# A relational graph layer: the bias product with 128-row weights shared by four graphs

## The edit

The weights of the bias product become a tile of 128 rows that the four graphs of a group share: it holds the degree row and the min(degree, 1) row of each of the four, one row of ones, each set again 32 rows further on, and zeros elsewhere. To pick the graph, the moving side is one of four bias tiles, multiplied by a mask of that graph's rows. The degrees come from VectorE's sums as columns of `degree_cols`; one matmul of 128 columns with the identity turns them into rows, in step 2 (was: a pass of 512 columns in step 3), and ScalarE copies those out. The table that is loaded first grows from 194 to 388 columns.

```diff
-KB = 64
 LOW = 32
+D_DEG, D_ANY, D_ONE = 0, G, 2 * G
 
 
 C_ID = 0
 C_SEL = C_ID + P
-C_LIM = C_SEL + KB
-C_END = C_LIM + 2
+C_COL = C_SEL + P
+C_MASK = C_COL + P
+C_END = C_MASK + G
...
-        t[[B_R, B_RR], C_SEL + m] = 1.0
-
-        t[B_SELF, C_SEL + m + 1] = 1.0
-        t[[B_ADJ, B_REV], C_SEL + m + 2] = 1.0
-
-        t[m, C_LIM:C_LIM + 2] = 0.0, N
-        t[m + 1, C_LIM:C_LIM + 2] = 1.0, 1.0
-        t[m + 2, C_LIM:C_LIM + 2] = 0.0, 1.0
+        for j in range(G):
+            t[[B_R, B_RR], C_SEL + m + D_DEG + j] = 1.0
+            t[[B_ADJ, B_REV], C_SEL + m + D_ANY + j] = 1.0
+            t[[m + D_DEG + j, m + D_ANY + j, m + D_ONE], C_MASK + j] = 1.0
+        t[B_SELF, C_SEL + m + D_ONE] = 1.0
+
+        t[:, C_COL + m + D_ONE] = 1.0
...
-        factors = [sb(f"factors{s}", [KB, G, N], fp32r) for s in range(2)]
+        degree_cols = [sb(f"degree_cols{s}", [P, P], fp32r) for s in range(2)]
+        factors = [sb(f"factors{s}", [P, N], fp32r) for s in range(2)]
+        deg_min1 = [sb(f"deg_min1{s}", [P, G]) for s in range(2)]
...
-            def degree_rows(of):
-
-                wait(pe, cast_done, of.group())
+            def factor_rows(of):
+
+                wait(pe, cols_done, 2 * of.group())
                 wait(pe, factors_done, of.group(-1))
-                nc.tensor.matmul(ps_deg[:, :], ones_r[:, :], a_r[of.gslot][:, :, :],
-                                 start=True, stop=True).then_inc(deg_row_done, 1)
+                nc.tensor.matmul(ps_factors[:, 0:N], degree_cols[of.gslot][:, :], ident_r[:, :],
+                                 start=True, stop=True).then_inc(factors_summed, 1)
 
             def bias_product(of):
 
                 if of.j == 0:
                     wait(pe, factors_done, of.group())
-                nc.tensor.matmul(ps_s[of.slot][:, 0:H], factors[of.gslot][:, of.j, :], bias_rhs[:, :],
+                nc.tensor.matmul(ps_s[of.slot][:, 0:H], factors[of.gslot][:, :], bias_of_graph[of.j][:, :],
                                  start=False, stop=True).then_inc(s_done, 1)
...
-                    wait(pe, bias_ready, 2)
+                    wait(pe, bias_ready, G)
                     bias_product(at + -2)
                     bias_product(at + -1)
                 if at.is_graph(1):
-                    degree_rows(at + -1)
+                    factor_rows(at + -1)
...
-                if at.j == 3 and at.group_exists(1):
-                    degree_rows(at + 1)
+                if at.j == 2 and at.group_exists(1):
+                    factor_rows(at + 2)
...
+            def keep_factors(of):
+
+                wait(act, factors_summed, of.group())
+                wait(act, s_done, of.graphs(-1 - G - of.j))
+                nc.scalar.copy(factors[of.gslot][:, :], ps_factors[:, 0:N]).then_inc(factors_done, 1)
...
+                    keep_factors(at + 2)
                 if at.is_graph(1):
+                    keep_factors(at + -1)
...
+            nc.vector.tensor_copy(ident_r[:, :], ident).then_inc(consts_ready, 1)
+            for s in range(2):
+                nc.vector.tensor_copy(degree_cols[s][:, :], tab[:, C_COL:C_COL + P]).then_inc(consts_ready, 1)
...
             def bias_side():
 
                 dve.wait_ge(bias_hi_done, 1)
-                nc.vector.tensor_copy(bias_rhs[0:LOW, :], bias_all[0:LOW, :].bitcast(fp32)).then_inc(bias_ready, 1)
-                nc.vector.tensor_tensor(bias_rhs[LOW:KB, :], ps_c[1][LOW:KB, 0:H], bias_all[LOW:KB, :].bitcast(fp32),
-                                        ALU.subtract).then_inc(bias_ready, 1)
+                low = slice(LOW, 2 * LOW)
+                nc.vector.tensor_copy(bias_parts[:, :], bias_all[:, :].bitcast(fp32)).then_inc(bias_split, 1)
+                dve.wait_ge(bias_split, 1)
+                nc.vector.tensor_tensor(bias_parts[low, :], ps_c[1][low, 0:H], bias_all[low, :].bitcast(fp32),
+                                        ALU.subtract).then_inc(bias_split, 1)
+                dve.wait_ge(bias_split, 2)
+                for j in range(G):
+                    nc.vector.tensor_scalar(bias_of_graph[j][:, :], bias_parts[:, :], tab[:, C_MASK + j:C_MASK + j + 1],
+                                            None, ALU.mult).then_inc(bias_ready, 1)
+
+            def degree_columns(of):
+
+                s = of.gslot
+                if of.is_graph(0):
+                    wait(dve, consts_ready, 6)
+                wait(dve, deg_done, of.group())
+                wait(dve, factors_summed, of.group(-2))
+
+                def columns(first):
+                    return degree_cols[s][:, 0:2 * LOW].rearrange("p (m c) -> p m c", c=LOW)[:, :, first:first + G]
+
+                sums = deg[s][:, :].unsqueeze(1).to_broadcast([P, 2, G])
+                nc.vector.tensor_copy(columns(D_DEG), sums).then_inc(cols_done, 1)
+                nc.vector.tensor_scalar(columns(D_ANY), sums, 1.0, None, ALU.min).then_inc(cols_done, 1)
 
             def degree_sums(of):
 
                 s = of.gslot
                 wait(dve, adj_loaded[s], of.transfers())
+                wait(dve, cols_done, 2 * of.group(-2))
+                wait(dve, deg_max_done, of.group(-2))
                 nc.vector.tensor_reduce(deg[s][:, :], adj_in[s][:, :, :], AX.X, ALU.add).then_inc(deg_done, 1)
 
-            def degree_factors(of):
+            def inverse_degrees(of):
 
                 s = of.gslot
-                wait(dve, deg_row_done, of.group())
-                wait(dve, s_done, of.graphs(-1 - G - of.j))
-                nc.vector.tensor_scalar(factors[s][:, :, :], ps_deg[0:KB, :].rearrange("p (j n) -> p j n", j=G),
-                                        tab[0:KB, C_LIM:C_LIM + 1], tab[0:KB, C_LIM + 1:C_LIM + 2],
-                                        ALU.max, ALU.min).then_inc(factors_done, 1)
                 wait(dve, deg_done, of.group())
-                nc.vector.tensor_scalar(deg[s][:, :], deg[s][:, :], 1.0, None, ALU.max).then_inc(deg_max_done, 1)
+                nc.vector.tensor_scalar(deg_min1[s][:, :], deg[s][:, :], 1.0, None, ALU.max).then_inc(deg_max_done, 1)
                 wait(dve, deg_max_done, of.group())
-                nc.vector.reciprocal(inv_deg[s][:, :], deg[s][:, :]).then_inc(inv_deg_done, 1)
+                nc.vector.reciprocal(inv_deg[s][:, :], deg_min1[s][:, :]).then_inc(inv_deg_done, 1)
...
+                    degree_columns(at + (G - 1))
```

More of the change, by code:

```diff
@@ L104, in graph_layer @@
         rel = sb("rel", [R, R_END])
-        e_sel = sb("e_sel", [R, 2, KB])
+        ident_r = sb("ident_r", [P, P], fp32r)
+        e_sel = sb("e_sel", [R, 2, P])
         biases = sb("biases", [5, H])
-        bias_all = sb("bias_all", [KB, H], fp32r)
-        bias_rhs = sb("bias_rhs", [KB, H], fp32r)
+        bias_all = sb("bias_all", [P, H], fp32r)
+        bias_parts = sb("bias_parts", [P, H])
+        bias_of_graph = [sb(f"bias_of_graph{j}", [P, H], fp32r) for j in range(G)]
         x_in = [sb(f"x_in{s}", [P, G, HC * N]) for s in range(2)]
@@ L162, in graph_layer @@
         banks = [ctx.enter_context(nc.psum_tensor(f"bank{i}", [P, 512], fp32)) for i in range(8)]
-        ps_deg = banks[0]
+        ps_factors = banks[0]
+        ps_flag = banks[0]
         ps_z = banks[2:4]
@@ L187, in graph_layer @@
         bias_hi_done = sem("bias_hi_done")
+        bias_split = sem("bias_split")
         bias_ready = sem("bias_ready")
+        cols_done = sem("cols_done")
         x_hi_done = sem("x_hi_done")
@@ L203, in graph_layer @@
         odd_summed = sem("odd_summed")
-        deg_row_done = sem("deg_row_done")
+        factors_summed = sem("factors_summed")
         factors_done = sem("factors_done")
@@ L379, in neighbour_product @@
             def neighbour_product(of):
+                if of.j == 0:
+                    wait(pe, cast_done, of.group())
                 wait(pe, z_hi_done, of.graphs())
@@ L384, in neighbour_product @@
                 if of.is_graph(0):
-                    wait(pe, consts_ready, 3)
+                    wait(pe, consts_ready, 6)
                 a = a_r[of.gslot][:, of.j, :]
@@ L451, in step @@
                     pe.wait_ge(rel_in, 32)
-                    bias_bank = ps_c[1][0:KB, 0:H]
+                    bias_bank = ps_c[1][:, 0:H]
                     nc.tensor.matmul(bias_bank, e_sel[:, 0, :], rel[:, R_WR:R_WR + H], start=True, stop=False)
                     nc.tensor.matmul(bias_bank, e_sel[:, 1, :], rel[:, R_WRR:R_WRR + H], start=False, stop=False)
-                    nc.tensor.matmul(bias_bank, tab[0:5, C_SEL:C_SEL + KB], biases[:, :],
+                    nc.tensor.matmul(bias_bank, tab[0:5, C_SEL:C_SEL + P], biases[:, :],
                                      start=False, stop=True).then_inc(bias_summed, 1)
-                if at.j == 3 and at.group_exists(1):
-                    degree_rows(at + 1)
+                if at.j == 2 and at.group_exists(1):
+                    factor_rows(at + 2)
                 if not at.is_graph(0) and not at.is_graph(1):
@@ L469, in _ @@
```

(24 more changed lines are left out.)

## The program it belongs to

```python
deg = adj.sum(-1)                                   # rdeg the same with the transposed adj
ctx = adj @ (x @ Wadj.T + badj) / where(deg > 0, deg, 1)
ctx += radj @ (x @ Wrev.T + brev) / where(rdeg > 0, rdeg, 1)
ctx += x @ Wself.T + bself
agg = einsum('bij,bijr->bir', adj, E[rels])          # rels = adj here, so row 1 of E
rel = agg @ Wr.T + br * deg[..., None]
...                                                 # the same for the reversed relation, with Wrr and brr
out = layernorm(x + ctx + rel)                      # over the 384 features
```

## Where the time went without the edit

| what | value |
|---|---|
| device time, median of 3 | 287.19 us |
| profiled execution: its span (its device time is within the three above, 286.95 to 287.38 us) | 285.4 us |
| TensorE matmul busy | 274.8 us (96% of the span), 1378 passes |
| VectorE / ScalarE busy | 207.1 us (73%) / 142.6 us (50%) |
| granted TensorE clock, 100 to 166 us | 1.00 |
| bias passes (L418), 64 rows, 384 columns | x64, mean 433 ns |
| degree passes (L411), 512 columns | x16, mean 392 ns |
| low neighbour products (L389) | one starts at 133.04 us, the second graph's at 20.57 us |
| HBM traffic | 111 GB/s over the span |

### Its profile

The page is one execution under the profiler, slowest core; times in us unless marked ns, Lnnn a source line. Parts: engine busy times, 40 slices in busy tenths (PEclk is TensorE's granted clock), DMA queues, the critical chain, the costliest instruction groups (busy, mean ns, idle before and its releaser), DMA issues.

```text
span 285.4 us, 4952 instructions
## 1 busy us (share of the span) xinstructions
PE 274.8 (96%) x1378; PEld 238.7 (84%) x1378; DVE 207.1 (73%) x694; ACT 142.6 (50%) x297; POOL 0.2 (0%) x4
## 2 busy tenths in 40 slices
PE   7899999999999999999999999999999999999980
PEld 5768898888889888988988898898889889888960
DVE  2869777877777786877778777777868777787774
ACT  3443555546445554644555464455546445554542
POOL 0000000000000000000000000000000000000000
PEclk9999999999999999999999999999999999999996
DMA  6934030615425061432606143250624326030306
GB/s 197 358 100 149 1 110 1 194 66 149 110 84 173 0 189 68 147 110 83 174 0 195 62 147 110 88 169 0 180 77 147 110 86 172 0 110 3 110 1 224
DMA packets 27030, 31.81 MB, mean 111 GB/s; under 512 B 1030, under 2 KB 26891, under 8 KB 27019
## 3 DMA queue, kind: packets, MB, share of 16 engines
q1 hardware_dynamic: 27018, 31.67, 35.8%
HBM read 19.09 MB, written 12.58 MB: 111 GB/s over the span
## 4 chain that ended last, share of the span: by engine, by line
PE 93%; DVE 2%; DMA 2%; SPq 1%; issue 1%; ACT 0%; ACTq 0%
PE bank L374 74%; PE bank L418 8%; PE bank L387 5%; PE bank L389 4%; DMA w_self<-WselfT 2%; PE bank L411 1%; DVE stats L793 0%; SPq L297 0%; PE bank L453 0%; PE bank L455 0%; ACT y_out L533 0%; DVE t_sum L785 0%; PE bank L454 0%; ACT self_hi L521 0%; DVE odd_scratch L763 0%
## 5 line engine op out<-in xcount | busy, mean ns | idle before, releaser
L515 ACT CAST x_hi<-x_in 128x384 fp32r<-128x384 f32 x64 | 32.8, 512 | 108.2 <-PE bank L418 106.5
L785 DVE SCALAR_TENSOR_TENSOR t_sum<-bank,inv_deg,s_sb 128x384 f32<-128x384 f32 x64 | 39.5, 617 | 52.2 <-PE bank L389 49.9
L374 PE MATMUL bank<-nb_hi,x_hi 128*128 128x384 f32 x192 | 51.0, 373 | 0.0
L533 ACT ACTIVATE y_out<-t_sum,shift,rstd 128x384 f32<-128x384 f32 x63 | 44.4, 710 | 5.3 <-DVE shift L827 3.4
L374 PE MATMUL bank<-self_hi,x_hi 128*128 128x384 f32 x192 | 44.5, 338 | 1.1 <-ACT self_hi L521 1.1
L374 PE MATMUL bank<-self_lo,x_hi 128*128 128x384 f32 x192 | 44.1, 337 | 0.0
L374 PE MATMUL bank<-nb_lo,x_hi 128*128 128x384 f32 x192 | 43.9, 337 | 0.0
L374 PE MATMUL bank<-self_hi,x_lo 128*128 128x384 f32 x192 | 43.7, 336 | 0.0
L374 PE MATMUL bank<-nb_hi,x_lo 128*128 128x384 f32 x192 | 43.7, 336 | 0.0
L691 DVE TENSOR_TENSOR x_lo<-x_in,x_hi 128x384 fp32r<-128x384 f32 x64 | 35.5, 555 | 9.9 <-ACT x_hi L515 9.5
L374 PEld LDWEIGHTS bank<-nb_hi,x_hi 128*128 128x128 f32 x192 | 30.7, 188 | 12.1 <-issue 11.7
(11 more groups left out here) (62 smaller groups left out, 193.5 us busy)
## 6 DMA issues: line engine op xcount, KB each, us to landing
x_in<-x_t SPq DMA_DIRECT2D x15, 768.0 KB, 4.5
out<-y_out SPq DMA_DIRECT2D x15, 768.0 KB, 3.9
adj_in<-adj SPq DMA_DIRECT2D x16, 256.0 KB, 4.3
out<-y_out SPq DMA_DIRECT2D x4, 192.0 KB, 2.7
w_self<-WselfT SPq DMA_DIRECT2D x3, 192.0 KB, 3.7
w_adj<-WadjT SPq DMA_DIRECT2D x3, 192.0 KB, 4.0
w_rev<-WrevT SPq DMA_DIRECT2D x3, 192.0 KB, 4.8
rel<-rel_weights SPq DMA_DIRECT2D x1, 424.0 KB
```

The costliest lines, as they stand in the source:

```text
L374: last = nc.tensor.matmul(bank[:, 0:H], lhs[slot][:, c * N:(c + 1) * N], rhs[:, c, :], start=(n == 0 and c == 0), stop=(closed and n == le ...
L515: nc.scalar.copy(x_hi[of.slot][:, :], x_in[of.gslot][:, of.j, :]).then_inc(x_hi_done, 1)
L533: nc.scalar.activation(y_out[done.gslot][:, done.j, :], t_sum[done.gslot][:, done.j, :], ACT.Identity, bias=shift[done.gslot][:, done.j:do ...
L785: nc.vector.scalar_tensor_tensor(out=t_sum[of.gslot][:, of.j, :], in0=ps_c[of.slot][:, 0:H], scalar=inv_deg[of.gslot][:, of.j:of.j + 1], i ...
```

## A guess before measuring

The prediction took TensorE to be the bound in the steady state. Its terms summed as 287.2 - 25 - 2 + 6 + 4.5 = 270.7 us; it said 270 us, with a range of 263 to 275 us.

## Timing with the edit

Change in run time: -3.4%.

The changed kernel takes 277.74 us (median of four, 277.24 to 278.23), and the kernel before, on the same chip, 287.07 us (286.70 to 287.38). The ratio is 0.966, with a 95% interval of 0.962 to 0.970: faster by 9.3 us, which is a little over half of the 17 us forecast, and above the range of 263 to 275 us. The profiled execution took 278.12 us, with a span of 276.2 us.

A forecast was written before the change was run, and what follows sets the result against it.

The forecast's parts named there:

- the mechanism of the gain: Around each bias pass on TensorE: 0.40 us a graph hangs on switching to 64 rows and back, gone with 128 rows.
- the shorter degree pass: TensorE's degree pass shrinks from 512 columns to 128: perhaps 2 us less in sum.
- the number of graphs that win: The 0.40 us around the bias pass is saved over some 63 graphs, 25 us.
- the price of the new waits: TensorE waiting for VectorE's late columns and at the kernel's beginning: 6 us plus 4.5 us, 10.5 us added.
- The steady wait at the factor matmul: In each group the factor matmul waits for VectorE's columns, weight load exposed: 0.4 us a group, 6 us in all.
- The lateness: VectorE's degree columns are ready after 3.95 us, while TensorE comes back after 3.70 us.
- The start: First groups: late second-group degree sums, late first bias product and a larger table to load, about 4.5 us together.
- the four masked tiles: At the kernel's beginning they make the first bias product some 1.5 us late and push the second group's degree sums on.
- the second group's columns: Second group's degree sums end at 22.67 us, but the factor matmul is wanted near 20.8 us.
- the other passes: No cost was counted for TensorE's remaining passes; TensorE was to come back after 3.70 us.
- The reverse outcome: The 0.40 us belongs to the bank and group switch and stays: about 295.7 us; chance of slower 0.05.

## Looking back

### Why the time fell by 9 us and not by 17

**The main cause of the measured outcome: 23.6 us won from the row count, 12.7 us given back because the factor matmul was put one step too early.** The bias product's 64-row weights stood between passes with 128 rows. With the row count alone raised to 128 in the kernel before, the upper half zeros, the kernel (from here on the padded kernel) took 263.68 us and not 287.26. The other way round, with the bias pass of the changed kernel cut to its first 64 rows, it took 296.31 us. And with the factor matmul and its copy moved from step 2 to step 3 of each group, the changed kernel took 265.02 us and not 277.74. Where the first and the last are added, -23.6 + 12.7 gives -10.9 us; the other 1.3 us up to the -9.5 us measured (277.74 - 287.26) are what the kernel with the moved factor matmul takes above the padded one. Their traces put 1.1 us of that at the start, where TensorE waits 1.2 us for the four bias tiles; behind it a slightly longer graph (2.0 us) and a shorter degree pass (1.9 us) cancel.

**Right: the mechanism of the gain.** The forecast gave the 0.40 us of stretch a graph around the 64-row bias pass to the switch of row count; the padded kernel has 3.71 us a graph and not 4.10, so 0.39 us. What costs is the switch, and not the 64 rows as such. The timeline of TensorE in the kernel before shows this at the start, where two bias passes follow each other:

```profile
19.08 0.68 PE L374 MATMUL bank<-nb_lo,x_hi 128*128 128x384 f32 x3
19.69 0.61 PE L418 MATMUL bank<-bias_rhs,factors 64*128 64x384 f32 x2
20.24 0.50 PE L387 MATMUL bank<-z_hi,a_r 128*128 128x512 f32 x1
20.57 0.33 PE L389 MATMUL bank<-z_lo,a_r 128*128 128x384 f32 x1
```

Two take 0.55 us, 0.18 us more than the 0.37 us of a single one, so the second costs what a 128-row pass costs (0.17 us); and the pass behind them is stretched (0.33 and not 0.23 us). The Trainium skill, "TensorEngine Tiling (Array Packing)", section "Key Properties", says that changing the tiling mode, and not just the tile, drains TensorE. By that rule a switch costs time each way, and the trace agrees: 0.39 us for the way there and back.

**Right: the shorter degree pass, 2 us forecast.** The 512-column pass made the graph that holds it 0.23 us longer in the kernel before (4.33 us from one low neighbour product to the next, 141.24 to 145.57, and not 4.10). The 128-column one adds 0.11 us where nothing waits (3.85 us in the mean and not 3.74). That is 0.12 us a group and 1.9 us over 15 groups.

**Mis-sized: the number of graphs that win.** The forecast counted 63 graphs. In the padded kernel the third graph's neighbour product is at 24.54 us, in the kernel before at 24.57: the start gave back what its first passes won, 0.16 us of it in a wait for the bias rows. Only some 60 graphs count, 23.6 us and not 25.

**The step that failed most: the price of the new waits, 10.5 us forecast and about 14 measured.** It has two parts, 6 us for the steady groups and 4.5 us for the start, and both were too small.

**The steady wait at the factor matmul: right in kind, too small in size.** The forecast expected VectorE's columns to be late in each group and put that at 0.4 us a group, 6 us in all. It was 12.7 - 4.7 = 8.0 us, which over the 14 groups behind the start is 0.57 us. The traces agree: two groups take 31.40 us in the changed kernel (58.10 to 89.50), 15.70 us each, and a group takes 15.07 us with the matmul a step later; the first and the last of the 14 wait less. The lateness was foreseen nearly right: from the end of a low neighbour product to the end of VectorE's columns it is 4.07 us (132.52 to 136.59) against a TensorE step of 3.74, so 0.33 us, where the forecast had 3.95 against 3.70. The wait itself is 0.33 us in the mean too ((6.9 - 2.3) / 14). The rest is what a wait does to the pipeline: the factor pass takes 0.17 us before the next one starts and not 0.05, and the low neighbour pass ahead of it, which other passes follow after 0.17 us, is let run out over its 0.34 us. The forecast held only its weight load to be exposed. That part alone shows in the changed kernel with the bias pass cut to 64 rows: there the factor matmul does not sit idle, but its weight load waits 0.31 us for the columns, and the step from the low neighbour pass to the own products takes 0.43 us and not 0.23.

**The start, 4.5 us forecast and about 6 measured: the clock was left out.** The waits that the forecast named came close: 1.2 us for the four masked tiles (it said 1.5 us) and 2.3 us for the second group's columns (it left 3 us for those). What it put at nothing is TensorE's clock. In the second wait, at 23.1 us, the granted clock fell to 0.50, which is 1.2 GHz, and it stayed there to 29.9 us. With the second group's degrees made earlier, so that this wait alone is gone, the clock stays at 1.00 there and the kernel takes 273.02 us: 4.7 us for a wait of 2.3 us, and 2.3 us of them are passes at the low clock. The Trainium skill, "TensorE: Matmul & The Clock Gate", "Part 1", describes a gate that lets the clock fall to half when the engine has been little busy. The trace shows that fall, with 0.85 us of work in the 2.0 us up to 22 us and 0.18 us in the next 2.4 us. With the bias tiles the start cost 5.9 us: the third graph's low neighbour product starts at 30.71 us, in the kernel before at 24.80.

**Put at nothing: the other passes, a graph of 3.74 us and not 3.70.** The padded kernel has 3.71 us a graph, the changed kernel and its three variants with the new tiles 0.03 us more than the matching kernel with the old ones (3.74 against 3.71; 4.13 against 4.10). Over 60 graphs that is about 2 us, as much as the shorter degree pass was to bring. It is not spread evenly. In the means over 36 graphs of each trace it lies in the first passes with `self_hi` (0.02 us together) and in the passes with `nb_hi` (0.03 us together), and the other steps give 0.01 us back. Its cause stays open: no run isolates it. It could be where the longer tiles put the others in memory; that was not tried.

Against the forecast the misses are 1.4 us (graphs that count), 2.0 us (steady waits), about 1.5 us (the start) and about 2 us (the longer graph), in sum 6.9 of the 7.0 us between its sum of 270.7 and 277.74. All four made the kernel slower than forecast.

The reverse outcome, in which the stretch belongs to the change of bank and stays, is ruled out by the padded kernel, which changes banks and operands as before.

### What to carry to other kernels

A short matmul with fewer rows between full ones is not a cheap one: read the pitch ahead of it, of it and behind it, and try the full row count with zeros, which here took four changed lines and gained 23.6 us, more than the restructured version (9.3 us). Even with its factor matmul moved, the restructured kernel stays 1.3 us behind the padded one (265.02 against 263.68 us). When a change shortens the bound engine's step, ask of each thing that another engine hands it once a group whether it still comes in time; the slack that the kernel before had was used up by the gain itself, and one step more distance returned it. And count a wait of TensorE at more than its length: at the start 2.3 us of wait cost 4.7 us, and 0.33 us in a group cost 0.57.

### What the runs showed of the hardware

- A pass with 64 rows between passes with 128 rows (384 columns each, granted clock 1.00) costs 0.39 us beyond its own 0.17 us, in three places: 0.09 us before it starts, 0.20 us on it, 0.1 us on what follows. Two 64-row passes in a row pay it once (0.55 us for both, 0.37 us for one).
- The granted clock stayed at 1.00 over a wait of 1.2 us, and fell to 0.50 when one of 2.3 us came 1 us behind it, 0.9 us into that second wait; it was back 5.4 us after the factor matmul that ended the wait. At 0.50 three passes of 384 columns had a pitch of 0.96 us, in place of 0.53.
- A matmul of 128 columns between passes of 384 had a pitch of 0.05 us when nothing waited for it, and 0.17 us behind a wait. With what it stretches behind it, it cost 0.11 us where nothing waited; one of 512 columns in its place cost 0.23 us.
- Where the weight load of a 128-column matmul waited 0.31 us while TensorE was still in the pass before, so that the matmul showed no idle time, the step from that pass to the one behind took 0.43 us and not 0.23.
